# Attention with a MoE layer: separate unit orders for the three engines, P times V in at most two runs a tile, and a row maximum without scaling

### What does this kernel compute?

```python
t = tokens * rsqrt(mean(tokens * tokens, -1) + eps) * rms_w
gates = sigmoid(t @ w_gates)
q, k, v = (einsum('bnd,hde->bhne', t, w) for w in (wq, wk, wv))
score = einsum('bhie,bhje->bhij', q, k) * scale        # then the causal mask
attn = softmax(score, axis=-1)
out = einsum('bhij,bhje->bhie', attn, v) * gates
pred_values = einsum('bhne,hed->bnd', out, wo)
x = layernorm(tokens + pred_values)
x = layernorm(x + moe(x))
```

### What does the change do?

Each of the three engines gets a list of units of its own: every unit has a place on one line of steps, made of its step, its rank in the stage and an offset by stage, and for ScalarE and VectorE a lag by stage is added before sorting. P times V, one unit for each bank before, is one unit for a tile of one or two banks and two units for a longer tile. The scores leave PSUM multiplied by minus the scale, with their minimum, and the exponential is taken with a factor of -1; rows of one bank write that minimum straight into the bias, and the multiplication of the maximum by the scale is gone. The reciprocal of the row's sum moves from the unit of Wo to that of P times V, with four buffers.

```diff
@@ -76,39 +76,55 @@
     n0, n1, n2, n3 = NORM_ORDER
...
 
-    def step_units(s, project):
-
-        units = []
-        if s < NT:
-            units += [("scores", s, h, c, w) for h in range(2) for c, w in chunks[s]]
-        stages = [units]
-        if 1 <= s <= NT:
-            stages.append([("turn", s - 1, h, c, w) for h in range(2) for c, w in chunks[s - 1]])
-        if 2 <= s < NT + 2:
-            stages.append([("times_v", s - 2, 0, c, w) for c, w in chunks[s - 2]])
-        if s >= 3:
-            stages.append([("times_wo", s - 3, 0, 0, 0)])
-        if project:
-            stages.append([("project", w, 0, c, 0) for w, c in project_at.get(s, [])])
-        else:
-            stages.append([(stage, 0, 0, c, 0) for stage, c in norm_at.get(s, [])])
-        placed = [((i + (0.7 if x[0] == "times_v" else 0.5)) / len(u), k, x) for k, u in enumerate(stages) for i, x in enumerate(u)]
-        return [x for _, _, x in sorted(placed, key=lambda y: y[:2])]
+    def pv_groups(s):
+
+        n = len(chunks[s])
+        cut = n // 2 if n > 2 else 0
+        return [(a, b) for a, b in ((0, cut), (cut, n)) if b > a]
+
+    PLACE = {"scores": -0.15, "turn": 1.0, "times_v": 0.77, "times_wo": 0.6, "project": 0.0}
+    ACT_LAG = {"scores": 0.1, "turn": -0.3, "times_v": -0.15, "project": -0.3}
+    DVE_LAG = {"turn": -0.2, "times_v": -0.4, "times_wo": 0.2}
+
+    def pair_units(last, lag):
+
+        placed = []
+        for s in range(NT + 3):
+            stages = []
+            if s < NT:
+                stages.append([("scores", s, h, c, w) for h in range(2) for c, w in chunks[s]])
+            if 1 <= s <= NT:
+                stages.append([("turn", s - 1, h, c, w) for h in range(2) for c, w in chunks[s - 1]])
+            if 2 <= s < NT + 2:
+                stages.append([("times_v", s - 2, 0, c, w) for c, w in pv_groups(s - 2)])
+            if s >= 3:
+                stages.append([("times_wo", s - 3, 0, 0, 0)])
+            if last:
+                stages.append([(stage, 0, 0, c, 0) for stage, c in norm_at.get(s, [])])
+            else:
+                stages.append([("project", w, 0, c, 0) for w, c in project_at.get(s, [])])
+            for k, units in enumerate(stages):
+                for i, x in enumerate(units):
+                    place = s + (i + PLACE.get(x[0], 0.5)) / len(units) + lag.get(x[0], 0.0)
+                    placed.append((place, s, k, i, x))
+        units = [x for _, _, _, _, x in sorted(placed)]
+        return units + [("turn_x", 0, 0, c, 0) for c in (n0, n1)] if last else units
 
 
     START = [("project", w, 0, c, 0) for c in range(NC) for w in (K, Q)] + [("project", V, 0, c, 0) for c in range(NC)]
-    fork = min(project_at)
-    HEAD = [x for s in range(fork) for x in step_units(s, False)]
-    MORE = [x for s in range(fork, NT + 3) for x in step_units(s, True)]
-    LAST = [x for s in range(fork, NT + 3) for x in step_units(s, False)] + [("turn_x", 0, 0, c, 0) for c in (n0, n1)]
+    PE_UNITS = [pair_units(last, {}) for last in (False, True)]
+    ACT_UNITS = [pair_units(last, ACT_LAG) for last in (False, True)]
+    DVE_UNITS = [pair_units(last, DVE_LAG) for last in (False, True)]
+    long_rows = {x: n for n, x in enumerate((s, h) for s in range(NT) if len(chunks[s]) > 1 for h in range(2))}
+    ROWS = len(long_rows)
 
     def numbered(units, stages):
         return {x: n for n, x in enumerate(x for x in units if x[0] in stages)}
 
-    fill_of = numbered(HEAD + MORE, ("scores", "project"))
-    last_fill_of = numbered(HEAD + LAST, ("scores", "project"))
+    fill_of = numbered(PE_UNITS[0], ("scores", "project"))
+    last_fill_of = numbered(PE_UNITS[1], ("scores", "project"))
     start_fill_of = numbered(START, ("project",))
-    high_of = {x: n for n, x in enumerate(x for x in MORE if x[0] == "project" and x[1] != V)}
+    high_of = {x: n for n, x in enumerate(x for x in PE_UNITS[0] if x[0] == "project" and x[1] != V)}
     start_high_of = {x: n for n, x in enumerate(x for x in START if x[1] != V)}
 
     def started(*unit):
...
@@ -510,12 +526,15 @@
                     nc.scalar.activation(rows[:, 1, cols, 0:D], rows[:, 0, cols, 0:D], ACT.Copy).then_inc(rows_ready, 1)
 
             def pair(p, units, fill_of):
-                def exps(s, h):
+                def exps(s, h, n):
                     w = (ORDER[s] + 1) * P
                     row = slice(2 * s + h, 2 * s + h + 1)
-                    act.wait_ge(row_max, p * (2 * NT) + (2 * s + h + 1))
+                    if (s, h) in long_rows:
+                        act.wait_ge(row_max, p * ROWS + (long_rows[s, h] + 1))
+                    else:
+                        act.wait_ge(freed, p * FREED + (KQ_FILLS + n + 1 + ONE))
                     nc.scalar.activation(probs[s % 2][h][:, 0:w], probs[s % 2][h][:, 0:w], ACT.Exp,
-                                         bias=nmax[:, row], scale=SCALE,
+                                         bias=nmax[:, row], scale=-1.0,
                                          accum_out=rsum[:, row]).then_inc(exp_done, 1)
 
                 def move(s, h, c, w):
...
-            pair(PAIRS - 1, HEAD + LAST, last_fill_of)
+                pair(p, ACT_UNITS[0], fill_of)
+            pair(PAIRS - 1, ACT_UNITS[1], last_fill_of)
 
             norm("stats", n3)
             norm("turn_x", n2)
...
@@ -709,7 +728,7 @@
                     ins = nc.vector.max_index(idx8[:, t, :], top8[:, t, :], logits[:, t, :])
                 link(ins)
 
-            LINKS = 5 * NT
+            LINKS = 3 * NT
             def pair(p, units, fill_of):
                 count = [0]
 
@@ -723,14 +742,14 @@
 
                         dve.wait_ge(turned, p * GROUPS + (ONE + group_end(s - 2, h)))
                     dve.wait_ge(fill, p * FILLS + (PROJECTIONS + n + 1))
+                    row = slice(2 * s + h, 2 * s + h + 1)
+                    least = cmin[:, h, c:c + 1] if (s, h) in long_rows else nmax[:, row]
                     nc.vector.tensor_scalar(
-                        probs[s % 2][h][:, c * BANK:c * BANK + w], ps_s[n % RING][:, 0:w], 1.0, None,
-                        ALU.mult, ALU.max, accum_out=cmax[:, h, c:c + 1]).then_inc(freed, 1)
-                    if c == len(chunks[s]) - 1:
-                        row = slice(2 * s + h, 2 * s + h + 1)
+                        probs[s % 2][h][:, c * BANK:c * BANK + w], ps_s[n % RING][:, 0:w], -SCALE, None,
+                        ALU.mult, ALU.min, accum_out=least).then_inc(freed, 1)
+                    if c == len(chunks[s]) - 1 and (s, h) in long_rows:
                         dve.wait_ge(freed, p * FREED + (KQ_FILLS + n + 1 + ONE))
-                        link_in(nc.vector.tensor_reduce(nmax[:, row], cmax[:, h, 0:c + 1], X, ALU.max, negate=True))
-                        nc.vector.tensor_scalar(nmax[:, row], nmax[:, row], SCALE, None, ALU.mult).then_inc(row_max, 1)
+                        nc.vector.tensor_reduce(nmax[:, row], cmin[:, h, 0:c + 1], X, ALU.min).then_inc(row_max, 1)
 
                 def move(s, h, c, w):
...
@@ -743,20 +762,23 @@
                             probsT[s % 2][h][:, c * BT:c * BT + w // P, :].rearrange("p n i -> p (n i)"),
                             ps_t[1][:, 0:w]).then_inc(moved1, 1)
 
+                def row_factor(s):
+                    dve.wait_ge(exp_done, p * (2 * NT) + (2 * s + 2))
+                    dve.wait_ge(acc_done, p * NT + (ONE + max(s - 3, 0)))
+                    r = rden[:, s % 4, :]
+                    link_in(nc.vector.tensor_tensor(r, rsum[:, 2 * s:2 * s + 2],
+                                                    gate1[:, ORDER[s], bass.ds(p * 2, 2)], ALU.mult))
+                    link_in(nc.vector.reciprocal(r, r))
+
                 def add(s):
 
                     t = ORDER[s]
-                    dve.wait_ge(exp_done, p * (2 * NT) + (2 * s + 2))
-                    r = rden[:, s % 2, :]
-                    link_in(nc.vector.tensor_tensor(r, rsum[:, 2 * s:2 * s + 2],
-                                                    gate1[:, t, bass.ds(p * 2, 2)], ALU.mult))
-                    link_in(nc.vector.reciprocal(r, r))
                     dve.wait_ge(wo_done, p * NT + (ONE + s + 1))
                     link_in(nc.vector.scalar_tensor_tensor(
-                        out=x_acc[:, t, :], in0=ps_o[s % 2][:, P:P + D], scalar=rden[:, s % 2, 0:1], in1=x_acc[:, t, :],
+                        out=x_acc[:, t, :], in0=ps_o[s % 2][:, P:P + D], scalar=rden[:, s % 4, 0:1], in1=x_acc[:, t, :],
                         op0=ALU.mult, op1=ALU.add))
                     nc.vector.scalar_tensor_tensor(
-                        out=x_acc[:, t, :], in0=ps_o[s % 2][:, P + D:P + 2 * D], scalar=rden[:, s % 2, 1:2], in1=x_acc[:, t, :],
+                        out=x_acc[:, t, :], in0=ps_o[s % 2][:, P + D:P + 2 * D], scalar=rden[:, s % 4, 1:2], in1=x_acc[:, t, :],
                         op0=ALU.mult, op1=ALU.add).then_inc(acc_done, 1)
 
                 for x in units:
@@ -767,6 +789,8 @@
```

(26 more changed lines are left out.)

### What did one profiled run look like?

One profiled execution on the slowest core, in us unless ns is written; L12 is line 12 of the kernel. 1 busy time (PEld: TensorE's weight loads), 2 busy tenths in 40 slices (PEclk: granted clock), 3 DMA queues, 4 the chain that ended last, 5 costly groups with the idle time before them and its releaser, 6 DMA issues.

```text
span 750.5 us, 16546 instructions
## 1 busy us (share of the span) xinstructions
PE 668.6 (89%) x5428; PEld 518.2 (69%) x5428; DVE 532.3 (71%) x1780; ACT 423.5 (56%) x909; POOL 106.9 (14%) x167
## 2 busy tenths in 40 slices
PE   4899999987999999599999989999996689899950
PEld 3577778755777776477777757777775455899940
DVE  4688776786877677588776788877678753377746
ACT  4766554575665547366564676655554322277745
POOL 2000000000000000000000000000001257488850
PEclk9899999998999999899999999999998699999985
DMA  6500000050000002200000079100007411233333
GB/s 160 122 2 1 2 2 2 1 114 3 2 1 1 3 2 50 68 2 1 2 2 2 1 156 127 2 1 1 3 1 254 84 37 54 67 89 90 87 95 108
DMA packets 56415, 33.81 MB, mean 45 GB/s; under 512 B 23808, under 2 KB 49664, under 8 KB 56320
## 3 DMA queue, kind: packets, MB, share of 16 engines
q1 hardware_dynamic: 53760, 27.37, 17.6%
q0 software_dynamic: 2560, 5.26, 2.1%
HBM read 14.75 MB, written 9.48 MB: 32 GB/s over the span
## 4 chain that ended last, share of the span: by engine, by line
PE 57%; issue 13%; DVE 12%; POOL 10%; ACT 5%; DMA 2%; SPq 1%; DVEq 0%; ACTq 0%; POOLq 0%
PE ps_o L1050 17%; PE ps_t L932 17%; PE ps_s L1015 9%; PE ps_s L1021 8%; POOL y_rows L458 4%; POOL x_sorted L442 4%; PE ps_o L1060 3%; DVE q_hl L645 2%; POOL row_all L449 1%; ACT probsT L528 1%; DVE k_l L645 1%; DVE probs L726 1%; PE ps_s L1019 1%; PE ps_s L943 1%; ACT k_h L477 1%
## 5 line engine op out<-in xcount | busy, mean ns | idle before, releaser
L726 DVE TENSOR_SCALAR_CACHE_REDUCE probs<-ps_s 128x512 f32<-128x512 f32 (+3 forms) x320 | 192.0, 607 | 81.8 <-PE ps_s L1021 68.0
L517 ACT ACTIVATE probs<-probs,nmax 128x128 f32<-128x128 f32 (+15 forms) x128 | 154.0, 1204 | 138.7 <-DVE nmax L733 138.3
L932 PE MATMUL ps_t<-ident,probs 128*128 128x128 f32 x1104 | 181.5, 281 | 22.9 <-ACT probs L489 11.3
L932 PEld LDWEIGHTS ps_t<-ident,probs 128*128 128x128 f32 x1104 | 130.9, 142 | 70.5 <-issue 29.6
L1050 PE MATMUL ps_o<-probsT,v_sb 128*64 128x128 f32 x2176 | 154.4, 280 | 0.0
L1015 PE MATMUL ps_s<-k_h,q_hl 128*128 128x512 f32 (+3 forms) x320 | 144.9, 453 | 6.4 <-issue 5.4
L1050 PEld LDWEIGHTS ps_o<-probsT,v_sb 128*64 128x64 f32 x2176 | 115.7, 136 | 38.7 <-issue 36.3
L1021 PE MATMUL ps_s<-k_l,q_hl 128*128 128x512 f32 (+3 forms) x320 | 128.3, 401 | 0.0
L528 ACT ACTIVATE probsT<-ps_t 128x512 f32<-128x512 f32 (+3 forms) x160 | 89.6, 560 | 62.2 <-PE ps_t L932 60.8
L742 DVE COPY probsT<-ps_t 128x512 f32<-128x512 f32 (+3 forms) x160 | 91.2, 570 | 26.7 <-PE ps_t L932 25.3
L1015 PEld LDWEIGHTS ps_s<-k_h,q_hl 128*128 128x128 f32 x320 | 62.1, 194 | 19.6 <-issue 14.8
(11 more groups left out here) (146 smaller groups left out, 754.8 us busy)
## 6 DMA issues: line engine op xcount, KB each, us to landing
k_h<-k_h SPq DMA_DIRECT2D x32, 128.0 KB, 2.4
k_l<-k_l SPq DMA_DIRECT2D x32, 128.0 KB, 2.3
w_all<-in_L_ffn_W SPq DMA_DIRECT2D x2, 2048.0 KB, 11.6
xg<-x_sorted SPq DMA_DIRECT2D x48, 64.5 KB
x_sorted<-zeros SPq DMA_DIRECT2D x12, 256.0 KB, 8.3
act_s<-y_rows SPq DMA_DIRECT2D x8, 256.0 KB, 4.7
x_acc<-in_L_attn_tokens SPq DMA_DIRECT2D x4, 256.0 KB, 3.8
out<-x_acc SPq DMA_DIRECT2D x4, 256.0 KB, 2.3
```

Of the source, the lines that this page charges most:

```text
L517: nc.scalar.activation(probs[s % 2][h][:, 0:w], probs[s % 2][h][:, 0:w], ACT.Exp, bias=nmax[:, row], scale=SCALE, accum_out=rsum[:, row]). ...
L726: nc.vector.tensor_scalar(probs[s % 2][h][:, c * BANK:c * BANK + w], ps_s[n % RING][:, 0:w], 1.0, None, ALU.mult, ALU.max, accum_out=cmax[ ...
L932: return nc.tensor.transpose(dst, src, ident[:, :])
```

### What were the times without the change?

| | |
|---|---|
| time, median of 3 runs | 750.24 us (748.7 to 752.53) |
| time of the profiled execution | 752.19 us |
| its span in the trace | 750.5 us |
| TensorE busy (products) | 668.6 us, 89% |
| VectorE busy | 532.3 us, 71% |
| ScalarE busy | 423.5 us, 56% |
| granted TensorE clock, mean | 0.951 |

### What did the forecast say?

The prediction took TensorE to bound the kernel in the attention loop, losing time between runs of work. Its terms summed as 750 - 22 - 2 + 4 = 730 us, with a range of 717 to 746 us.

### What happened to the run time?

The kernel after takes 711.86 us (median, 709.89 to 713.55), beside 748.78 us for the kernel before on the same chips.

What follows compares the result with a forecast made beforehand.

Steps and rivals of the forecast that it cites:

- TensorE bounds the loop, and each run of P times V costs 0.34 us beside its products: Attention loop: TensorE idles 0.17 us before and behind each P times V run; 64 runs fewer save 21.8 us.
- The row maximum counts as nothing, since VectorE and ScalarE have slack: Row maximum on VectorE: dropped scaling and single-bank reductions ready each exponential 0.2 to 0.35 us earlier, counted as no gain.
- The orders may take 2 us of waits: Transposes waiting for ScalarE's copy, 8.8 us in 300 us of the loop: separate orders save 2 us.
- 4 us are lost where runs wait for more copies: P times V: merged runs now wait until more copies have landed, adding 4 us.
- The way to a slower kernel: an exponential in front of a copy that TensorE needs, in each step: New orders misplace exponential and copy in each of 64 steps, 0.52 us each: adds 33 us, near 761; slower chance 0.11.

### Why was the prediction too high?

The main cause of the measured 5.0% is that P times V runs 96 times instead of 160, together with an order of ScalarE's work that lets TensorE take those longer runs without waiting for copies. Neither gives it alone. With the new orders, going back to one run a bank of keys gave 21.5 us back (734.42 us, against 711.86; all differences here go by the ratios to the kernel before, since the chips differ). With the old order, the same merging of runs made the kernel 18 us slower (740.94 to 761.17 us): the weight loads stood 16.1 us less before P times V, but 37.1 us more before the transposes, where the waits for ScalarE's copies rose from 12.8 to 52.7 us.

Taken in one sequence, by ratios to the kernel before at 7.5 us for 1%:

| step | ratio | step in us |
|---|---|---|
| before | 1 | |
| maximum without scaling, earlier reciprocal | 0.9884 | -8.7 |
| separate orders, still one run a bank | 0.9782 | -7.7 |
| runs merged: the kernel after | 0.9496 | -21.5 |

The intervals reach 1.4 to 2 us to either side of each ratio, so a step is known to about 2.5 us.

Another sequence would split it otherwise, since the steps act on each other: with the runs merged, the separate orders are worth 47 us (1.0121 to 0.9496).

*TensorE bounds the loop, and each run of P times V costs 0.34 us beside its products.* Right in its size, under the new orders. The prediction took 0.17 us of idle before a run and 0.17 us behind it, times 64 runs saved, as 21.8 us; the step that merges the runs measured 21.5 us. The trace of the kernel after shows the same two times 0.17 us around a run of 28 products as around one of 16. That the two agree to 0.3 us is partly luck, since the idle of weight loads is not time that TensorE loses one for one. Counted by the starts of products in the traces of this step, the gaps into and out of P times V shrink by 29 us in all, and the gaps that take their place grow by 11 us: some 18 us, or 0.29 us a run, are its pauses. The Trainium skill, "TensorEngine Tiling (Array Packing)", section Key Properties, says that a change of tiling mode drains TensorE, while a change of tile alone doesn't; the trace agrees in that weight loads stand idle wherever products with 128 columns of weights and those with 64 meet, mostly for 0.17 us, while transposes behind scores, both with 128, follow after 0.04 us at the median.

*The row maximum counts as nothing, since VectorE and ScalarE have slack.* This step failed. With the maximum and the earlier reciprocal alone the kernel took 740.94 us, 8.7 us less than before, and the idle before the weight loads of the transposes fell by 8.2 us, from 70.5 to 62.3. In the kernel after, the maximum by itself is still worth about 4 us (717.11 us with the old maximum). ScalarE's 60% busy share hid that it goes through its list in order: in the kernel before, it stood 138.7 us in front of its exponentials, nearly all for the row maximum, and a copy behind a late exponential can only come later. A busy share below 100% is no slack where the engine's next piece is one that TensorE waits for. How the 8.7 us divide between the maximum and the reciprocal was not separated.

*The orders may take 2 us of waits.* This term was too small. With one run a bank they gave 7.7 us, and the idle before the transposes fell from 62.3 to 45.5 us. With the runs merged they are far larger: with all three engines on TensorE's list the kernel took 741.38 us, 27 us more than with lists of their own, and ScalarE's own list alone took 23 us of that back (716.35 us). The timeline of the kernel after shows what it does: a copy goes right ahead of the exponential of 1792 columns, which then lies under TensorE's scores, transposes and run of 28 products, so that TensorE does not stand for the next copy behind it. The Trainium skill, "TensorE: Matmul & The Clock Gate", section "Architectural detail: the array is 16× 32×32, not 1× 128×128", calls the queues of ScalarE and VectorE strict first in, first out; the trace agrees: with the runs merged in the old order, a copy whose data were ready stood behind an exponential of 2.01 us, and TensorE's weight loads for 1.56 us.

*4 us are lost where runs wait for more copies.* There is next to no sign of it in the kernel after: of the idle before the loads of P times V, 20.8 us, 17.9 us are "issue", and its products waited 0.2 us for VectorE's copies.

*The way to a slower kernel: an exponential in front of a copy that TensorE needs, in each step.* The change as made did not do this, but the mechanism is real: with merged runs in the old order the kernel took 761.17 us, beside the 761 us that the prediction gave for it. That the totals match is luck. The prediction's 33 us were 64 waits of 0.52 us; measured were 51 waits of 1.03 us on average, and a net loss of 18 us from merging, set off in part by the 8.7 us of the maximum and the reciprocal. The mistake was to see it as a risk of the new orders only, and not as a price that the old order asked of the merged runs, which the new orders had to remove.

The three terms together, 8.7 us gained instead of none, 7.7 instead of 2, and no loss instead of 4, make 18 us: the distance from the predicted 730 to the measured 712. The terms of one sequence always add up to the whole, so that they do is no proof of the split.

Open: why merging hurts in the old order was seen in its waits, but in both orders the length of a run and its place in the step were changed together; and the part of the new places on TensorE's own list (20 us, 761.17 to 741.38 us with merged runs and one list for all engines) was not taken apart by stage.

### What carries over to other kernels?

When one engine bounds a pipeline, count its pauses between kinds of work and merge runs of the kind that costs a pause, but look in the same step at who must deliver while the longer run goes. The lists of the helping engines need orders of their own: short work that frees a buffer of the bounding engine ahead of long work that only has to be done by the next step. Judge a helping engine by whether the bounding engine waits for the piece at the head of its list, not by its busy share.

### What did the runs show of the hardware?

The idle of the weight loads before a run of P times V depends on what stands before it. In the kernel before, from the timeline:

```profile
239.05 0.39 PE L1021 MATMUL ps_s<-k_l,q_hl 128*128 128x512 f32 x1
...
239.29 0.60 PE L932 MATMUL ps_t<-ident,probs 128*128 128x128 f32 x4
...
239.81 0.85 PEld L1050 LDWEIGHTS ps_o<-probsT,v_sb 128*64 128x64 f32 x16 [0.17 <-issue]
...
245.22 0.40 PE L1021 MATMUL ps_s<-k_l,q_hl 128*128 128x512 f32 x1
...
245.55 0.85 PEld L1050 LDWEIGHTS ps_o<-probsT,v_sb 128*64 128x64 f32 x16 [0.36 <-issue]
245.55 1.09 PE L1050 MATMUL ps_o<-probsT,v_sb 128*64 128x128 f32 x16
```

Behind transposes the loads idle 0.17 us, behind the scores of a bank 0.36 us here. They begin 0.08 and 0.07 us before the end of the product in front (239.89 and 245.62 us): they wait until it is nearly through. Counted in the traces, 56 runs stood directly behind scores before, all of 512 columns, with idles mostly of 0.24 or 0.36 to 0.37 us, and 12 after, all of 128 columns, which idled 0.07 us at the median.

The longer idle is not a greater loss, for the product in front is still going on. Behind scores of 512 columns, transposes start 0.24 us (239.05 to 239.29) and a run of P times V 0.33 us (245.22 to 245.55) after the start of the product in front. Behind a transposition, the medians over the kernel before are 0.11 us to the next transposition and 0.20 us to a run of P times V. Going into a run so costs some 0.09 us more in both places, an estimate from these starts. What the place of a run is worth was tried by no experiment of its own.
